# Only half a's state prepared ahead of layer 0, half b's preparation inserted in the first steps of the loops

## The chip, the cores and the metric

One Trainium2 chip; the kernel runs as one program on 8 of its cores, each with its own data and no exchange between them. The metric is device time in microseconds (us) of the slowest core. Engines of a core: PE (TensorE, matrix products), DVE (VectorE), ACT (ScalarE), POOL (GpSimd) and SP (SyncE, which here only issues DMAs). Each works through its own instruction list in order and meets the others at semaphores.

## What is computed

Two sequences of 1024 tokens, 128 features. Each core computes the whole attention stack for one sequence and outputs 256 of its tokens, with the expert gate for these 256.

```python
xn = _layernorm(x, axis=-1)
# 8 layers, on all 1024 tokens of the sequence
for i in range(B):
    residual = x
    Q = _feature_map(jnp.einsum('nsd,hdk->nshk', x, Wq[i]) + bq[i])   # elu(x) + 1
    Kf = _feature_map(jnp.einsum('nsd,hdk->nshk', x, Wk[i]) + bk[i])
    V = jnp.einsum('nsd,hdk->nshk', x, Wv[i]) + bv[i]
    KV = jnp.sum(Kf * V, axis=1)
    sumK = jnp.sum(Kf, axis=1)
    Z = 1.0 / (Q * sumK[:, None] + 1e-06)
    att = (Q * KV[:, None] * Z).reshape(n, s, H * K)
    y = jax.nn.gelu(att @ Wo[i] + bo[i])
    x = _layer_norm(y + residual, ln1_s[i], ln1_b[i])
    residual = x
    h = jax.nn.gelu(jax.nn.gelu(x @ W1[i] + b1[i]) @ W2[i] + b2[i])
    x = _layer_norm(h + residual, ln2_s[i], ln2_b[i])
# beside it: 32 experts, the best 4 per token, and a shared one, of xn
out = x_in + s * _silu(ffn(xn))
```

## The kernel before

The 1024 tokens of the sequence lie in the free dimension, features in the 128 partitions, in two halves of 512: a (tokens 0 to 511) and b. A unit of work is one of 8 column blocks of q, k or v for one half, such as `k:0_a`. PE makes it in three matmuls (`project`, L1092), since state and weights are split in an upper and a lower part, `_h` and `_l`. Behind `k` come `exp_k` on ACT (L957) and `phi_k` on DVE (L675), behind `q` come `exp_q` (ACT, L964), `curve_q` (DVE, L690), `phi_q` (DVE, L696), later `lnphi` (ACT, L969) and `tanh` (ACT, L982), behind `v` comes `kv` (DVE, L684). Then follow the output projection (`out`, L1147), normalisations and the two-step MLP.

The order on each engine is written out by hand: the lists `PE_ORDER`, `ACT_ORDER`, `DVE_ORDER` and `POOL_ORDER`, one cycle each per layer, which `steps` yields. Step numbers below count from the first step of layer 0. PE's begin k:0_a, q:0_a, q:1_a, q:2_a, q:3_a, k:1_a, q:4_a, k:2_a, v:0_a, q:5_a, v:1_a, q:6_a, k:3_a. ACT's begin exp_k:0_a, exp_q:0_a, exp_q:1_a, exp_q:2_a, exp_q:3_a, exp_k:1_a, exp_q:4_a, exp_k:2_a, exp_q:5_a, lnphi:0_a, exp_q:6_a, lnphi:1_a, exp_k:3_a. DVE's begin phi_k:0_a, curve_q:0_a, phi_q:0_a, curve_q:1_a, curve_q:2_a, phi_q:1_a, phi_q:2_a, phi_k:1_a, curve_q:3_a, curve_q:4_a, phi_q:3_a, phi_k:2_a, phi_q:4_a, curve_q:5_a, kv:0_a, phi_q:5_a, curve_q:6_a, phi_k:3_a.

Ahead of these cycles stands the opening. SP loads x in two halves, then weights. DVE takes statistics of both halves (`statistics`, L530), ACT guesses the inverse root (`guess_rstd`, L903), DVE corrects it and normalises four 128-token blocks a half (`normalise`, L542; blocks at L552). PE transposes the blocks (L1122) into one PSUM bank per half. ACT copies a bank to `state_h` (`state_upper_part`, L919), DVE makes `state_l` (`state_lower_part`, L563), ACT copies the state itself (`state_copy`, L923). ACT makes the upper part and the scaled copy of each half of the key weights (a "piece"; `upper_key_weights`, L910), and the upper part of each value piece (L915), POOL subtracts for the lower parts (`split_by_quarters`, L1031), DVE does both for the query pieces (`split_query_weights`, L555). Before the first transposes and between the two halves PE runs filler matmuls (`keep_busy`, L1112; `WARM` gives how many calls). Some items are inserted ahead of a step of the cycle: the dictionaries `late_opening` of DVE and ACT.

What ties the orders together in the first steps: q:4_a needs the second query piece; k:4_a and v:4_a the second key and value pieces; v:0_a's bank is half a's turned bank and waits for its copies, q:6_a's bank is half b's and waits for `state_copy(1)` and `state_lower_part(1)`.

The SP queue goes on with load_up(1), which waits for POOL's split of the first MLP weight (`up_split`), then layer 1's pieces, the expert weights w13, and per layer wo, the MLP weights, the expert weights' columns (`load_spread`) and the next layer's pieces.

Of the kernel before, what the change touches and what calls it, by code (L numbers as in the profile page):

```python
# [27 lines left out]
P = 128  # L28
# [26 lines left out]
def recurrent_attention_gated_by_experts(nc: bass.Bass, t: dict, out: bass.AP):  # L55
    _, TB, D = t["x"].shape
# [17 lines left out]
    with ExitStack() as whole:  # L74
# [68 lines left out]
        with ExitStack() as c:  # L143
# [50 lines left out]
            WARM = (10, 4)  # L194
# [240 lines left out]
            def _(sp):  # L435
# [18 lines left out]
                for m in (1, 0, 2):  # L454
                    for g in range(2):
                        load_projection(sp, 0, m, g)
# [21 lines left out]
                for layer in range(1, LAYERS):  # L478
# [7 lines left out]
                    if layer < LAST:  # L486
                        sp.wait_ge(up_split, layer + 1)
                        load_up(sp, layer + 1)
# [4 lines left out]
                    if layer >= FIRST_WEIGHTED:  # L493
                        load_spread(PER_LAYER * (layer - FIRST_WEIGHTED))
                    if layer < LAST:
# [12 lines left out]
            def _(v):  # L508
# [134 lines left out]
                statistics(0)  # L643
                bias_tables()
                statistics(1)
                normalise(0)
                normalise(1)
                state_lower_part(0)
                split_query_weights(0)
                late_opening = {3: (split_query_weights, 1), 6: (state_lower_part, 1)}  # L650
# [4 lines left out]
                for at_step, (kind, layer, h, b) in enumerate(steps(DVE_ORDER, DVE_LAST)):  # L655
                    if at_step in late_opening:
                        opening, which = late_opening[at_step]
                        opening(which)

# [232 lines left out]
            def _(sc):  # L892
# [7 lines left out]
                sc.dma_start(table_f[:, :, :, :], t["table_f"]).then_inc(table_f_in, 16)  # L900
# [31 lines left out]
                guess_rstd(1)  # L932
                state_upper_part(0)
                state_upper_part(1)
                upper_key_weights(1)
# [4 lines left out]
                late_opening = {2: (state_copy, 0), 3: (own_copy,), 4: (upper_value_weights, 1), 6: (state_copy, 1)}  # L940
# [89 lines left out]
            def _(pool):  # L1030
# [23 lines left out]
                for g in range(2):  # L1054
                    pool.wait_ge(w_upper[1][g], 1)
                    split_by_quarters(w_l[1][g], raw[1][g], w_h[1][g]).then_inc(w_split[1][g], 1)
                for g in range(2):
                    pool.wait_ge(w_upper[2][g], 1)
                    split_by_quarters(w_l[2][g], raw[2][g], w_h[2][g]).then_inc(w_split[2][g], 1)
# [31 lines left out]
            def _(pe):  # L1091
# [27 lines left out]
                for k in range(2):  # L1119
                    for block_ in range(TB // 2):  # L1120
                        pe.wait_ge(opened, mark[f"normed{k * TB // 2 + block_}"])
# [190 lines left out]
```

## Time and profile before

| | us |
|---|---|
| runs before | 592.78, 604.10, 604.03 (median 604.03) |
| profiled execution, device time | 592.79 |
| its span, slowest core (core 2) | 591.1 |
| spans of the 8 cores | 588.5 to 591.1 |
| granted TensorE clock, mean of each core | 0.990 to 0.996 of full speed |
| busy: PE, DVE, ACT, POOL | 549.5, 499.7, 518.8, 80.2 |

The profile is of one execution on the slowest core, if no other is named; times count from that core's first instruction. A row of the timeline gives the start, the duration, the engine, the line of the kernel, the operation, the tile written and those read, and how many instructions were merged; in brackets stands how long the engine was idle before it, and what released it. Names are the program's without their numbers, so `w<-w` of the opening is the normalisation of x, which lies in the same memory as the expert weights.

### The profile page before, as it was taken

How to read it: one execution, taken by the hardware profiler on the slowest of the kernel's cores; microseconds unless marked ns; L12 is line 12 of the kernel's file. 1: busy time of each engine (PE TensorE's matmuls, PEld its weight loads, DVE VectorE, ACT ScalarE, POOL GpSimd, SP SyncE). 2: the span in 40 equal slices, each digit the busy share in tenths (PEclk: the TensorE clock that was granted, in tenths of full speed). 3: DMA queues.
4: the chain of work that ended last, by engine and by line, in shares of the span. 5: the costliest groups of instructions: out<-in, count | busy, mean ns of one | idle time of the engine just before them, and what ended most of it. 6: DMA issues, size and time to landing. Idle time of an engine off the chain costs nothing.

```text
span 591.1 us, 7431 instructions; the slowest of 8 cores (588.5 to 591.1 us)
## 1 busy us (share of the span) xinstructions
PE 549.5 (93%) x1950; PEld 354.9 (60%) x1950; DVE 499.7 (85%) x1296; ACT 518.8 (88%) x795; POOL 80.2 (14%) x149
## 2 busy tenths in 40 slices
PE   5899998999989999899998999989999899999985
PEld 5575445764557645576455764657746577465873
DVE  6899589995799958999589995899958999589962
ACT  2799888899988999889998899988999889998584
POOL 2500013001230011200113001130010300104000
PEclk7999999999999999999999999999999999999998
DMA  7260005000032000500005000050000510030000
GB/s 221 58 225 22 16 0 143 2 18 19 0 65 108 18 18 2 140 30 19 18 1 167 4 19 18 1 139 32 17 20 1 125 45 0 2 120 18 2 0 11
DMA packets 15610, 27.79 MB, mean 47 GB/s; under 512 B 2320, under 2 KB 4816, under 8 KB 15312
## 3 DMA queue, kind: packets, MB, share of 16 engines
q1 hardware_dynamic: 15424, 27.21, 15.9%
q8 instruction: 16, 0.26, 0.2%
q14 instruction: 26, 0.21, 0.1%
q10 hardware_dynamic: 144, 0.10, 0.1%
HBM read 27.14 MB, written 0.16 MB: 46 GB/s over the span
## 4 chain that ended last, share of the span: by engine, by line
DVE 46%; PE 29%; issue 15%; ACT 9%; DMA 1%; DVEq 0%; ACTq 0%
PE bank L1147 14%; DVE phi_k L675 11%; DVE query L696 8%; DVE phi_k L684 7%; DVE query L690 4%; ACT L897 2%; PE bank L1218 2%; DVE state L828 2%; PE bank L1176 1%; PE bank L1206 1%; ACT query L982 1%; PE bank L1200 1%; PE bank L1196 1%; PE bank L1188 1%; PE bank L1197 1%
## 5 line engine op out<-in xcount | busy, mean ns | idle before, releaser
L1147 PE MATMUL bank<-query,wo_scaled 128*128 128x512 f32 (+1 forms) x240 | 107.3, 583 | 2.5 <-issue 2.0
L957 ACT ACTIVATE phi_k<-bank,bias_k_steps 128x512 int32<-128x512 f32 x128 | 87.4, 692 | 24.6 <-PE bank L1110 24.3
L897 ACT ACT_TABLE_LOAD x76 | 97.5, 1283 | 1.4
L675 DVE SCALAR_TENSOR_TENSOR phi_k<-bank,bias_k,phi_k 128x512 f32<-128x512 f32 x128 | 93.7, 745 | 2.7 <-ACT phi_k L957 2.7
L964 ACT ACTIVATE query<-bank,table_f 128x512 f32<-128x512 f32 (+1 forms) x120 | 79.3, 674 | 11.2 <-PE bank L1110 10.4
L696 DVE SCALAR_TENSOR_TENSOR query<-bank,bias_q,query 128x512 f32<-128x512 f32 (+1 forms) x120 | 85.5, 727 | 0.2
L684 DVE CUSTOM_DVE_ANT_0 phi_k<-phi_k,bank 128x512 f32<-128x512 f32 x128 | 85.0, 682 | 0.0
L1147 PEld LDWEIGHTS bank<-query,wo_scaled 128*128 128x128 f32 x240 | 44.2, 190 | 50.9 <-issue 38.7
L982 ACT ACTIVATE query<-query,half_ln_c 128x512 f32<-128x512 f32 (+1 forms) x120 | 74.3, 696 | 0.4 <-DVE half_ln_c L711 0.3
L969 ACT ACTIVATE query<-query 128x512 f32<-128x512 f32 (+1 forms) x120 | 69.9, 614 | 0.1
L1104 PE MATMUL bank<-state_h,wk_h 128*128 128x512 f32 x128 | 53.1, 415 | 11.1 <-DVE state_h L847 6.9
L1033 POOL TENSOR_TENSOR wv_l<-raw_v,wv_h 128x128 fp32r<-128x128 f32 x64 | 37.3, 618 | 160.2 <-DVE wv_h L864 159.7
L1104 PE MATMUL bank<-state_h,wq_h 128*128 128x512 f32 (+1 forms) x120 | 47.3, 394 | 7.0 <-ACT y L1022 5.2
L828 DVE SCALAR_TENSOR_TENSOR mid<-bank,table_g,y 128x512 f32<-128x512 f32 (+1 forms) x15 | 11.0, 733 | 50.2 <-ACT y L1027 50.2
L1206 PE MATMUL bank<-hidden,ff 128*128 128x512 f32 (+1 forms) x120 | 53.4, 578 | 0.0
L1110 PE MATMUL bank<-state_l,wk_h 128*128 128x512 f32 x128 | 51.6, 403 | 0.9
L1104 PE MATMUL bank<-state_h,wv_h 128*128 128x512 f32 x128 | 51.8, 405 | 0.6
L1105 PE MATMUL bank<-state_h,wk_l 128*128 128x512 f32 x128 | 50.8, 397 | 0.0
L1105 PE MATMUL bank<-state_h,wv_l 128*128 128x512 f32 x128 | 50.6, 395 | 0.0
L1110 PE MATMUL bank<-state_l,wv_h 128*128 128x512 f32 x128 | 50.6, 395 | 0.0
L690 DVE TENSOR_SCALAR query<-query 128x512 int32<-128x512 f32 (+1 forms) x120 | 50.1, 419 | 0.0
L1085 POOL TENSOR_TENSOR wo_scaled_sum<-wo_scaled 128x512 f32<-128x512 f32 x7 | 9.0, 1281 | 284.3 <-DVE wo_scaled L736 284.3
(178 smaller groups left out, 1011.1 us busy)
## 6 DMA issues: line engine op xcount, KB each, us to landing
raw_k<-in_wqkv SPq DMA_DIRECT2D x16, 256.0 KB, 6.1
raw_q<-in_wqkv SPq DMA_DIRECT2D x16, 256.0 KB, 6.8
raw_v<-in_wqkv SPq DMA_DIRECT2D x16, 256.0 KB, 6.5
wo<-in_wo SPq DMA_DIRECT2D x16, 256.0 KB, 2.7
w<-in_w SPq DMA_DIRECT2D x1, 2176.0 KB, 12.8
up<-in_ff SPq DMA_DIRECT2D x8, 256.0 KB, 3.1
ff<-in_ff SPq DMA_DIRECT2D x8, 256.0 KB, 6.7
spread<-weight_columns SPq DMA_DIRECT2D x10, 192.0 KB, 4.9
```

The costliest lines, as they stand in the source:

```text
L675: v.scalar_tensor_tensor(out=place, in0=bank_of("k", b, h)[:, :], scalar=bias_k1[:, layer, b:b + 1], in1=place.bitcast(I32), op0=ALU.add, ...
L684: v.tensor_tensor_reduce(place[:, :], place[:, :], bank_of("v", b, h)[:, :], 1.0, 0.0, ALU.mult, ALU.add, part_kv[:, h, b:b + 1]).then_inc ...
L690: v.tensor_scalar(place.bitcast(I32), place, 1.0, Q_STEPS, ALU.min, ALU.mult)\
L696: v.scalar_tensor_tensor(out=place, in0=bank_of("q", b, h)[:, 0:n], scalar=bias_q1[:, layer, b:b + 1], in1=place.bitcast(I32), op0=ALU.add ...
L897: sc.preload_act_table_set(name)
L957: sc.activation(phi_k[u % RING_K][:, :].bitcast(I32), bank_of("k", b, h)[:, :], ACT.Exp, scale=1.0 / K_STEPS, bias=bias_k_steps[:, layer, ...
L964: sc.activation(query[u % RING_Q][:, 0:n], bank_of("q", b, h)[:, 0:n], ACT.Exp, scale=1.0 / Q_STEPS, bias=table_f[:, layer, 0, b:b + 1]).t ...
L982: sc.activation(query[u % RING_Q][:, 0:n], query[u % RING_Q][:, 0:n], ACT.Tanh, scale=0.5, bias=half_c[:, b:b + 1]).then_inc(tanh_done, 1)
L1104: pe.matmul(o, w_h[m][g][:, cols], state_h[:, at], start=True, stop=False)
L1105: pe.matmul(o, w_l[m][g][:, cols], state_h[:, at], start=False, stop=False)
L1110: pe.matmul(o, w_h[m][g][:, cols], state_l[:, at], start=False, stop=True).then_inc(ready, 1)
L1147: pe.matmul(bank_of(kind, 0, h)[:, 0:n], wg[:, b, :], query[u % RING_Q][:, 0:n], start=(b == 0), stop=(b == CB - 1)).then_inc(out_done[h], 1)
```

## The change

Ahead of the first steps of layer 0 only half a's state is made. On DVE `normalise(0)` comes directly behind `statistics(0)`, and `normalise(1)`, `split_query_weights(1)` and `state_lower_part(1)` are inserted ahead of steps 4, 8 and 12, each followed by a wait on DVE's own results. On ACT `guess_rstd(1)`, the second key piece, `state_copy(0)`, `own_copy`, `state_upper_part(1)`, the second value piece and `state_copy(1)` go ahead of steps 1, 2, 3, 4, 6, 8 and 10. On PE half b's transposes (`turn(1)`) go ahead of step 8, v:0_a. The filler is 36 calls ahead of half a's transposes and 14 behind them, where it was 10 and 4. SP loads table_f itself behind x (ACT did), and the first pieces in the order k0, v0, q0, k1, v1, q1; POOL splits them as k0, v0, k1, v1. In later layers SP issues the spread columns ahead of the MLP weight.

```diff
-            WARM = (10, 4)
+            WARM = (36, 14)
+            TURN_STEP = 8
...
-                for m in (1, 0, 2):
-                    for g in range(2):
+                sp.dma_start(table_f[:, :, :, :], t["table_f"]).then_inc(table_f_in, 16)
+                for g in range(2):
+                    for m in (1, 2, 0):
                         load_projection(sp, 0, m, g)
...
-                    if layer < LAST:
-                        sp.wait_ge(up_split, layer + 1)
-                        load_up(sp, layer + 1)
                     if layer == FIRST_WEIGHTED:
                         sp.wait_ge(columns_done, 1)
                         sp.dma_start(columns, cw_t[:, :]).then_inc(columns_out, 16)
                         sp.wait_ge(columns_out, 16)
                     if layer >= FIRST_WEIGHTED:
                         load_spread(PER_LAYER * (layer - FIRST_WEIGHTED))
+                    if layer < LAST:
+                        sp.wait_ge(up_split, layer + 1)
+                        load_up(sp, layer + 1)
...
                 split_centres()
                 statistics(0)
+                normalise(0)
                 bias_tables()
+                split_query_weights(0)
+                state_lower_part(0)
                 statistics(1)
-                normalise(0)
-                normalise(1)
-                state_lower_part(0)
-                split_query_weights(0)
-                late_opening = {3: (split_query_weights, 1), 6: (state_lower_part, 1)}
+                late_opening = {4: (normalise, 1), 8: (split_query_weights, 1), 12: (state_lower_part, 1)}
...
                         opening(which)
+                        v.wait_ge(opened, n_opened[0])
...
-                sc.dma_start(table_f[:, :, :, :], t["table_f"]).then_inc(table_f_in, 16)
...
                 guess_rstd(0)
                 upper_key_weights(0)
-                guess_rstd(1)
                 state_upper_part(0)
-                state_upper_part(1)
-                upper_key_weights(1)
                 upper_value_weights(0)
...
-                late_opening = {2: (state_copy, 0), 3: (own_copy,), 4: (upper_value_weights, 1), 6: (state_copy, 1)}
+                late_opening = {1: (guess_rstd, 1), 2: (upper_key_weights, 1), 3: (state_copy, 0), 4: (own_copy,),
+                                6: (state_upper_part, 1), 8: (upper_value_weights, 1), 10: (state_copy, 1)}
...
                 for g in range(2):
-                    pool.wait_ge(w_upper[1][g], 1)
-                    split_by_quarters(w_l[1][g], raw[1][g], w_h[1][g]).then_inc(w_split[1][g], 1)
-                for g in range(2):
-                    pool.wait_ge(w_upper[2][g], 1)
-                    split_by_quarters(w_l[2][g], raw[2][g], w_h[2][g]).then_inc(w_split[2][g], 1)
+                    for m in (1, 2):
+                        pool.wait_ge(w_upper[m][g], 1)
+                        split_by_quarters(w_l[m][g], raw[m][g], w_h[m][g]).then_inc(w_split[m][g], 1)
...
                 keep_busy(WARM[0])
-                for k in range(2):
-                    for block_ in range(TB // 2):
-                        pe.wait_ge(opened, mark[f"normed{k * TB // 2 + block_}"])
-                        ins = pe.transpose(turn_ps[k][:, block_ * P:(block_ + 1) * P], xn[:, k * TB // 2 + block_, :], ident[:, :])
+                def turn(k):
+
+                    for j in range(k * TB // 2, (k + 1) * TB // 2):
+                        pe.wait_ge(opened, mark[f"normed{j}"])
+                        ins = pe.transpose(turn_ps[k][:, j % (TB // 2) * P:(j % (TB // 2) + 1) * P], xn[:, j, :], ident[:, :])
                     ins.then_inc(turned, 1)
-                    if k == 0:
-                        keep_busy(WARM[1])
-
-                for fill in steps(PE_ORDER, PE_LAST):
+
+                turn(0)
+                keep_busy(WARM[1])
+                for at_step, fill in enumerate(steps(PE_ORDER, PE_LAST)):
+                    if at_step == TURN_STEP:
+                        turn(1)
```

## Rows read from the trace of the kernel before

**Rows 1.** Timeline of DVE, first phi_k, on core 1 and on core 2.
```profile
core 1 of [0, 1, 2, 3, 4, 5, 6, 7], span 588.5 us
14.85 0.75 DVE L675 SCALAR_TENSOR_TENSOR phi_k<-bank,bias_k,phi_k 128x512 f32<-128x512 f32 x1 [1.77 <-ACT phi_k L957]
core 2 of [0, 1, 2, 3, 4, 5, 6, 7], span 591.1 us
17.11 0.75 DVE L675 SCALAR_TENSOR_TENSOR phi_k<-bank,bias_k,phi_k 128x512 f32<-128x512 f32 x1 [2.71 <-ACT phi_k L957]
```

**Rows 2.** Busy time by stretch, core 2, layer 0's projections; PEclk 1.00 is full.
```profile
core 2: us, PE busy (x) PEld busy (x) DVE busy (x) ACT busy (x) POOL busy (x), PEclk, DMA share, GB/s
20.00:25.00 5.00, 3.17 (x13) 2.15 (x13) 5.00 (x10) 2.91 (x5) 4.84 (x9) 1.00 0.00 0
```

**Rows 3.** Timeline of PE in the opening, first row of core 0, others of core 2.
```profile
2.57 4.63 PE L1115 MATMUL bank<-average 128*128 128x128 f32 x20 [2.57 <-POOL tie L1050]
...
2.58 3.83 PE L1115 MATMUL bank<-average 128*128 128x128 f32 x20 [2.58 <-POOL tie L1050]
11.45 1.91 PE L1115 MATMUL bank<-average 128*128 128x128 f32 x8
13.15 1.06 PE L1122 MATMUL bank<-ident,w 128*128 128x128 f32 x4
13.87 0.78 PE L1104 MATMUL bank<-state_h,wk_h 128*128 128x512 f32 x1
16.15 0.39 PE L1104 MATMUL bank<-state_h,wq_h 128*128 128x512 f32 x1
16.85 0.40 PE L1104 MATMUL bank<-state_h,wq_h 128*128 128x512 f32 x1
```

**Rows 4.** Timeline of ACT in the opening, core 2.
```profile
7.01 0.21 ACT L906 ACTIVATE ln_var_x<-var 128x4 f32<-128x4 f32 x1 [4.49 <-DVE var L540]
14.25 0.60 ACT L921 ACTIVATE state_h<-bank 128x512 fp32r<-128x512 f32 x1 [1.96 <-PE bank L1122]
14.74 0.62 ACT L912 ACTIVATE wk_h<-raw_k 128x512 fp32r<-128x512 f32 x1
16.30 0.68 ACT L957 ACTIVATE phi_k<-bank,bias_k_steps 128x512 int32<-128x512 f32 x1
```

**Rows 5.** Timeline of DVE in layer 0's first steps, core 2.
```profile
19.09 0.72 DVE L557 TENSOR_SCALAR wq_h<-raw_q 128x512 fp32r<-128x512 f32 x1
20.46 1.28 DVE L690 TENSOR_SCALAR query<-query 128x512 int32<-128x512 f32 x2
27.20 0.41 DVE L690 TENSOR_SCALAR query<-query 128x512 int32<-128x512 f32 x1
29.13 0.74 DVE L675 SCALAR_TENSOR_TENSOR phi_k<-bank,bias_k,phi_k 128x512 f32<-128x512 f32 x1
```

**Rows 6.** Timeline of DVE in the opening, the two normalisations of core 0.
```profile
8.31 1.72 DVE L552 TENSOR_SCALAR w<-w,moments,rstd 128x128 f32<-128x128 f32 x4
9.95 0.15 DVE L546 TENSOR_TENSOR corr<-rstd 128x4 f32<-128x4 f32 x1
10.53 1.12 DVE L552 TENSOR_SCALAR w<-w,moments,rstd 128x128 f32<-128x128 f32 x4
```

**Rows 7.** Busy time of core 2 ahead of its transposes; timeline of PE, core 5.
```profile
8.50:10.40 1.90, 0.00 (x0) 0.00 (x0) 1.76 (x8) 0.41 (x2) 1.70 (x4) 0.58 1.03 337
...
9.61 1.24 PE L1122 MATMUL bank<-ident,w 128*128 128x128 f32 x4 [3.18 <-DVE w L552]
```

**Rows 8.** SP's timeline and waits, landing of the pieces, their next reader; core 2.
```profile
25.03 0.33 SPq L139 DMA_DIRECT2D up<-in_ff  x1
SPq L139 <- POOL up_l L1033: 209.3, 7, 35.1
DMA to landing us min/median/max: 3.6/6.5/8.1
59.79 0.56 DVE L870 TENSOR_SCALAR wq_h<-raw_q 128x512 fp32r<-128x512 f32 x1
```

## The prediction

> **What bounds the kernel now.** I read first the span and the start of DVE's first phi_k, the first work that needs the state, on two cores. On core 1 that start is at 14.85 us of a span of 588.5, on core 2, the slowest, at 17.11 of 591.1 [rows 1]. The rest of the span is 573.65 and 573.99 us. So what comes after this start takes the same time on both, and a microsecond won or lost in the opening reaches the end whole. The slowest core is the one that starts last.
>
> Next, a stretch of layer 0's projections: from 20 to 25 us DVE works 5.00 of 5.00 us while PE works 3.17 [rows 2]. There DVE is the bound, and what is added to it, or what it waits for, is paid whole.
>
> Then the timeline of the opening on core 2. PE runs its second filler from 11.45 us, turns half b from 13.15 and starts k:0_a at 13.87 [rows 3]. ACT does not go to exp_k:0_a when these matmuls end: from 14.25 it makes half b's state_h, two copies for the second key piece and one for the value piece, and comes to exp_k:0_a at 16.30 [rows 4]. That is what the change takes out of the way.
>
> **Part 1, what stands ahead of the first phi_k after the change.** Half b's transposes, its state_h and the second key piece (on ACT 0.5 us for each copy, three of them from 14.74 to 16.30 [rows 4]) leave this path. Half a's norms are no later than before: table_f now goes ahead of the weights on SP, but x is still first. What takes their place is the filler on PE. A filler call is two of the 128x128 records. At half clock (1.2 GHz) 8 records take 1.91 us on core 2: (1.91 - 0.42) / 7 = 0.213 us a record, 0.43 a call; core 0's whole first burst of 20 ran at that pace, to 7.2 us [rows 3]. At full clock (2.4 GHz) I take half of that, 0.213 a call. Core 2's first 20 records end 0.8 us sooner than core 0's, so about 7 of them ran at full clock and it rose at about 5.3 us [rows 3]; core 0's rose later than 7.2.
>
> The first burst is now 36 calls, and PE can't turn half a before it ends. If the clock rises at 5.3, (5.3 - 2.57) / 0.43 = 6.3 calls are done by then, the other 29.7 take 6.3 us, and the burst ends at 11.6. With a rise at 7.2 the same sum gives 12.6, with 8.5 it gives 13.2, and with none 2.57 + 36 x 0.43 = 18.1. The slowest of eight cores counts, and two cores differ by 2 us or more, so I take 8.5: 13.2. Then come four transposes at full clock (half of the 0.72 us from 13.15 to 13.87 [rows 3], and a start: 0.45) and 14 calls (3.0), and k:0_a starts at 16.65. At full clock a unit of three matmuls takes 0.70 (16.15 to 16.85 [rows 3]) and its last one ends 0.2 later; so ACT starts exp_k:0_a at 17.5, and DVE phi_k 0.81 behind it (16.30 to 17.11 [rows 4, 1]): 18.3. Core 2 had 17.11. So the opening costs 1.2 us. Bounds: a gain of 0.4 (a rise at 5.3 on all cores), and a loss of some 9 (never at full clock; as each core shown rose while it was busy, I leave that out of the range).
>
> **Part 2, DVE's loop.** Before, phi_k:3_a, the 18th step, starts at 29.13, 12.0 us after the first, with no hole between [rows 5, 1]. After, with the first at 18.3: ACT has guess_rstd(1) at 18.1 (two small ones of 0.21 [rows 4], 0.35), exp_q:0_a to 19.1, the second key piece (two at 0.52), exp_q:1_a 20.0 to 20.7, state_copy, exp_q:2_a, own_copy, exp_q:3_a, exp_k:1_a to 23.2. DVE waits 0.15 us for the first exp_q and 0.55 for the second, has curve_q:1_a done at 21.1, and then normalise(1). Its three small ones take 0.58 (9.95 to 10.53 [rows 6]), its four blocks 1.12 alone and 1.72 beside GpSimd's split, as on core 0 [rows 6], and its new wait 0.1: 1.8 to 2.4. GpSimd's split of the second key piece falls on part of it, so I take 2.1. The Trainium skill says in "GPSIMD Engine Reference", section 8, Key points, that GpSimd shares its SBUF interfaces with VectorE and contends with its two-port and two-input instructions. By that rule all of the step would be at the dearer figure, and the sum 0.3 us more; the two rows of core 0 agree with it in direction.
>
> So normalise(1) ends at 23.2. curve_q:2_a, phi_q:1_a, phi_q:2_a and phi_k:1_a reach 25.6, and split_query(1) 26.8 (1.2; it had 1.37 from 19.09 to 20.46 beside GpSimd [rows 5]). Only now may PE do q:4_a. It has had nothing since k:1_a ended at about 21.2, 5.6 us, as all that stands behind q:4_a in its order waits too, turn(1) among it. On core 2 the granted clock fell when PE stood from 6.4 to 10.4 (0.58 over 8.5 to 10.4), and on core 5 the transposes after 3.18 idle us took 1.24 [rows 7], the half-clock size. So I take half clock: q:4_a's matmuls 1.6 us (twice 0.70, and 0.2), k:2_a from 28.2 for 1.3, turn(1) from 29.4 to 30.5 (1.10, as from 13.15 to ACT's 14.25 [rows 3, 4]). ACT in its order has state_upper(1) ahead of exp_q:4_a: 30.5 to 31.0, then exp_q:4_a to 31.7. DVE was done with curve_q:3_a at 27.15 and its next is curve_q:4_a; phi_k:2_a and all else queue behind. It stands for 4.6 us. The Trainium skill, "TensorE: Matmul & The Clock Gate", in "Why this matters for your kernels", advises against idle gaps between bursts of matmuls, since they drop the clock. That rule speaks against this order; by it the sum is the one made here, and with the clock up it would be rival (a)'s.
>
> From 31.75: curve_q:4_a, phi_q:3_a, phi_k:2_a and state_lower(1) reach 34.1. PE meanwhile waits at q:6_a for state_copy(1), 34.15 to 34.7. q:6_a and k:3_a then give exp_q:6_a at 35.7, a lnphi, and exp_k:3_a from 36.8 to 37.5. DVE starts phi_k:3_a at 37.55, after 0.7 us of waiting for it. So 12.0 us have become 19.25, +7.2: 0.7 for the first two waits, 2.1 normalise(1), 4.6 the stall, 0.7 the last wait, less 0.9 for GpSimd's splits, which mostly run outside this stretch now (two curve_q had 1.28 us beside them, one has 0.41 without [rows 5]). Behind this point the old order runs on at DVE's pace. Bounds: 4.5 (clock up, normalise at 1.8) and 9 (a half-clock q:6_a and k:3_a too).
>
> **Part 3, what I cost at nothing.** SP waits for up_split with load_up(1), at 25.03 before [rows 8]; GpSimd gets the second value piece some 12 us later, so that load, layer 1's six pieces and w13 behind it go from 25 to about 37. The first reader is the copy of a query piece at 59.79, and a piece lands in at most 8.1 us [rows 8]: 40.2 + 8.1 leaves 11 us of cover; past it each us late is a us. v:4_a, which needs the split value piece, is far behind in PE's order. In the later layers the spread load moves ahead of load_up on SP, whose 7 waits for up_l's split are 209.3 us long; the issue of the spread falls into them [rows 8]. I put at most 1 us on it either way.
>
> **Sum.** The profiled execution took 592.79 us with its span of 591.1. With 1.2 and 7.2, in all 8.4, it is 601.2. The three runs shown are 592.78, 604.10 and 604.03: the profiled one is at their low level, their median 11.3 above. I give 601 for the low level, and the range reaches over the upper.
>
> **Rivals.**
> (a) The clock stays up while PE stands. For it: in rows 2 PE has holes at a clock of 1.00; against it: rows 7. Then q:4_a, k:2_a and turn(1) take 0.7, 0.7 and 0.65, exp_q:4_a ends at 30.2 and DVE stands 3.1 instead of 4.6: 599.7.
> (b) The opening pays, and it is not slower. The mechanism: half b's turn goes through in PE's holes and DVE never stands at curve_q:4_a. With all 50 calls at full clock phi_k starts at 2.57 + 7.7 + 0.45 + 3.0 + 0.9 + 0.8 = 15.4, and normalise(1) less the contention is added: -1.7 + 2.1 - 0.9 = -0.5, so 592. At that start the point is where all of DVE's waits together come to 0.5 us, and with phi_k at 18.3 no stall is short enough. Against it: the orders force the chain split_query(1), q:4_a, turn(1), state_upper(1), exp_q:4_a.
> (c) PE stays at half clock far into the loop, never busy enough. A unit takes 1.40 instead of 0.70; with six units before DVE has a backlog, 6 x 0.70 = 4.2 more: 605.4.
> (d) The moves leave all as it was, since x's arrival and not the order bounds the opening: 593. Against it: rows 4, where ACT is at half b's work when k:0_a is ready.
>
> **Chances.** My forecast 0.57, (a) 0.16, (b) and (d) together 0.12, (c) 0.15. The forecast's own range is 598 to 605. 8 in 10, with the upper level of the runs shown (601 + 11.3 = 612), is 597 to 612. A measurement of this kernel tells some 2%, 12 us, from no change. Slower by that needs 604.7, which (c) reaches and the forecast's upper end touches: 0.16. Faster needs 581, which no case gives: 0.02. Same 0.82.
>
> **What would show it.** PE's first burst ending between 11.6 and 13.2 with every transpose behind it; DVE's first phi_k at 16.7 to 18.3; normalise(1)'s blocks in the loop; DVE idle for 3 to 5 us ahead of its fifth curve_q, with ACT as the releaser, and a granted clock of 0.5 there; the span less the start of phi_k:3_a as before (562.0). It is wrong if DVE has no such hole, or if the later layers take another time than before.

## The result, and the profile after

| | before | after |
|---|---|---|
| median of the runs | 598.42 (592.78 to 604.10) | 613.41 (612.24 to 613.63) |
| profiled execution, device time | 592.79 | 612.24 |
| its span, slowest core | 591.1 (core 2) | 610.5 (core 0) |
| busy: PE, DVE | 549.5, 499.7 | 574.2, 502.5 |

The changed kernel is slower: ratio 1.0344, 95% interval 1.0319 to 1.0369. This ratio sets it against the two faster executions of before (592.8) alone, without the two at 604, and so is larger than that of the medians. I had forecast 601, with 612 as the end of the range. The spans by core, from the list of cores of the profiled execution after the change, show that two things are in this number:

```profile
core: us from the first to the last instruction, mean granted TensorE clock
core 0: 610.5 us, clock 0.942
core 1: 610.3 us, clock 0.942
core 2: 599.7 us, clock 0.990
core 3: 601.7 us, clock 0.989
core 4: 600.2 us, clock 0.990
...
```

Six cores take 599.7 to 601.7, where all eight took 588.5 to 591.1 before. Cores 0 and 1 take 10 us more than these six, at a lower mean clock. In the three other executions timed here, 8, 6 and 6 cores had a clock of 0.942 to 0.943 and spans of 610.6 to 611.9.

**The first thing: the opening and the first steps.** Core 4, one of the six that kept their clock ("undisturbed" below), is read first. PE's timeline (start, duration, engine, line, operation, tiles, count, idle time and releaser):

```profile
2.57 10.84 PE L1112 MATMUL bank<-average 128*128 128x128 f32 x72 [2.57 <-POOL tie L1049]
13.25 0.60 PE L1120 MATMUL bank<-ident,w 128*128 128x128 f32 x4
13.69 3.29 PE L1112 MATMUL bank<-average 128*128 128x128 f32 x28
16.73 0.48 PE L1101 MATMUL bank<-state_h,wk_h 128*128 128x512 f32 x1
...
27.32 0.79 PE L1101 MATMUL bank<-state_h,wq_h 128*128 128x512 f32 x1 [5.66 <-DVE wq_l L561]
28.76 0.63 PE L1101 MATMUL bank<-state_h,wk_h 128*128 128x512 f32 x1
30.04 1.06 PE L1120 MATMUL bank<-ident,w 128*128 128x128 f32 x4
```

The 72 records of the first burst end at 13.41, k:0_a starts at 16.73, where [rows 3] had 13.87. Then PE stands for 5.66 us ahead of q:4_a, released by the lower part of the second query piece. The same core by windows (per stretch: busy time and count of PE, PEld, DVE, ACT, POOL, then the granted clock, the DMA share and GB/s) shows the clock fall in this stand and be low behind it:

```profile
24.00:27.00 3.00, 0.00 (x0) 0.00 (x0) 2.97 (x7) 0.00 (x0) 0.00 (x0) 0.66 0.00 0
27.00:31.00 4.00, 3.68 (x11) 3.00 (x12) 0.60 (x2) 0.00 (x0) 0.00 (x0) 0.50 0.01 2
31.00:40.00 9.00, 7.19 (x30) 5.48 (x30) 7.30 (x15) 7.26 (x13) 4.03 (x9) 0.95 0.13 39
```

DVE's and ACT's timelines of that core:

```profile
17.79 0.69 ACT L956 ACTIVATE phi_k<-bank,bias_k_steps 128x512 int32<-128x512 f32 x1 [2.79 <-PE bank L1107]
...
31.14 0.60 ACT L922 ACTIVATE state_h<-bank 128x512 fp32r<-128x512 f32 x1 [7.64 <-PE bank L1120]
31.63 0.68 ACT L963 ACTIVATE query<-bank,table_f 128x512 f32<-128x512 f32 x1
```

```profile
18.61 0.75 DVE L677 SCALAR_TENSOR_TENSOR phi_k<-bank,bias_k,phi_k 128x512 f32<-128x512 f32 x1 [1.80 <-ACT phi_k L956]
...
21.04 0.62 DVE L692 TENSOR_SCALAR query<-query 128x512 int32<-128x512 f32 x1 [0.40 <-ACT query L963]
...
22.64 1.11 DVE L554 TENSOR_SCALAR w<-w,moments,rstd 128x128 f32<-128x128 f32 x4
...
27.18 0.42 DVE L692 TENSOR_SCALAR query<-query 128x512 int32<-128x512 f32 x1
32.34 0.43 DVE L692 TENSOR_SCALAR query<-query 128x512 int32<-128x512 f32 x1 [4.74 <-ACT query L963]
...
38.21 0.75 DVE L677 SCALAR_TENSOR_TENSOR phi_k<-bank,bias_k,phi_k 128x512 f32<-128x512 f32 x1 [0.33 <-ACT phi_k L956]
```

The first phi_k is at 18.61, phi_k:3_a at 38.21; on core 2, the slowest before, they were at 17.11 and 29.13 [rows 1, 5]. The span less 38.21 is 561.99, and on core 2 before it was 591.1 - 29.13 = 561.97. So against that core all that the change did to core 4 lies ahead of 38.21 us, 9.1 us of it: 1.5 ahead of the first phi_k and 7.6 behind it.

**The second thing: two cores lose 11.6 us later.** On core 0 phi_k:3_a starts at 36.95, sooner than on core 4. But its span less that is 573.55. DVE's row for it, and core 0 by windows, columns as above:

```profile
36.95 0.75 DVE L677 SCALAR_TENSOR_TENSOR phi_k<-bank,bias_k,phi_k 128x512 f32<-128x512 f32 x1 [0.32 <-ACT phi_k L956]
...
36.00:38.00 2.00, 2.00 (x11) 1.59 (x10) 1.68 (x5) 1.69 (x4) 0.35 (x1) 1.00 0.29 25
38.00:40.00 2.00, 2.00 (x10) 1.64 (x9) 1.99 (x6) 2.00 (x5) 0.00 (x0) 0.88 1.26 310
...
46.00:150.00 104.00, 101.78 (x315) 66.42 (x314) 89.04 (x254) 88.69 (x136) 10.14 (x16) 0.81 0.16 46
150.00:195.00 45.00, 44.12 (x119) 25.19 (x118) 30.39 (x58) 37.61 (x52) 8.85 (x15) 0.81 0.22 63
195.00:205.00 10.00, 10.00 (x43) 7.93 (x43) 10.00 (x27) 8.64 (x16) 0.00 (x0) 0.95 0.00 0
205.00:500.00 295.00, 282.41 (x976) 178.34 (x975) 257.03 (x634) 272.07 (x409) 37.78 (x60) 1.00 0.15 42
```

The granted clock is at full until 38 us, then at 0.81, neither of the two levels, 1.2 and 2.4 GHz, and full again from about 198. From 205 to 500 PE does the work that core 2 did before, in the same time; the same stretches of core 2 before the change:

```profile
150.00:195.00 45.00, 42.37 (x156) 28.46 (x156) 40.66 (x95) 39.73 (x60) 8.05 (x12) 1.00 0.21 57
205.00:500.00 295.00, 282.70 (x981) 179.29 (x980) 256.96 (x636) 272.10 (x409) 37.80 (x60) 1.00 0.15 41
```

With 0.81, PE becomes the bound of this part of the kernel. Of the chain that ended last, the page gives after the change:

```profile
PE 47%; DVE 34%; issue 12%; ACT 6%; DVEq 0%; POOL 0%; ACTq 0%; POOLq 0%
```

and before it DVE had 46% of it and PE 29%.

### The profile page after: what moved, and what is told of

Read it like the earlier page. It is cut to its first block, busy times and chain, and to the rows that moved or that the text cites. A ratio compares the mean times of both kernels' runs of the same rounds, so it can differ in the third digit from the quotient of the medians.

```text
span 610.5 us, 7578 instructions; the slowest of 8 cores (599.7 to 610.5 us)
## 1 busy us (share of the span) xinstructions
PE 574.2 (94%) x2022; PEld 377.0 (62%) x2022; DVE 502.5 (82%) x1296; ACT 519.5 (85%) x795; POOL 78.5 (13%) x149
## 4 chain that ended last, share of the span: by engine, by line
PE 47%; DVE 34%; issue 12%; ACT 6%; DVEq 0%; POOL 0%; ACTq 0%; POOLq 0%
PE bank L1147 17%; DVE phi_k L677 8%; DVE query L698 5%; DVE phi_k L686 5%; PE bank L1101 5%; PE bank L1107 4%; PE bank L1102 4%; DVE query L692 3%; PE bank L1206 3%; PE bank L1112 2%; PE bank L1218 2%; ACT L899 2%; PE bank L1176 2%; PE bank L1188 1%; PE bank L1200 1%
## 5 line engine op out<-in xcount | busy, mean ns | idle before, releaser
L1147 PE MATMUL bank<-query,wo_scaled 128*128 128x512 f32 (+1 forms) x240 | 113.1, 611 | 1.6 <-issue 1.5
L956 ACT ACTIVATE phi_k<-bank,bias_k_steps 128x512 int32<-128x512 f32 x128 | 87.3, 691 | 29.4 <-PE bank L1107 28.4
L1147 PEld LDWEIGHTS bank<-query,wo_scaled 128*128 128x128 f32 x240 | 46.3, 198 | 52.8 <-issue 43.3
L1101 PE MATMUL bank<-state_h,wq_h 128*128 128x512 f32 (+1 forms) x120 | 48.7, 406 | 13.1 <-DVE wq_l L561 5.7
L1032 POOL TENSOR_TENSOR wv_l<-raw_v,wv_h 128x128 fp32r<-128x128 f32 x64 | 35.7, 592 | 179.1 <-DVE wv_h L866 165.7
L1206 PE MATMUL bank<-hidden,ff 128*128 128x512 f32 (+1 forms) x120 | 56.5, 606 | 0.0
L1101 PE MATMUL bank<-state_h,wv_h 128*128 128x512 f32 x128 | 53.1, 415 | 0.4
L1107 PE MATMUL bank<-state_l,wq_h 128*128 128x512 f32 (+1 forms) x120 | 48.0, 400 | 0.0
## 6 DMA issues: line engine op xcount, KB each, us to landing
w<-in_w SPq DMA_DIRECT2D x1, 2176.0 KB, 13.2
```

What stands on the lines that cost most here:

```text
L956: sc.activation(phi_k[u % RING_K][:, :].bitcast(I32), bank_of("k", b, h)[:, :], ACT.Exp, scale=1.0 / K_STEPS, bias=bias_k_steps[:, layer, ...
L1101: pe.matmul(o, w_h[m][g][:, cols], state_h[:, at], start=True, stop=False)
L1107: pe.matmul(o, w_h[m][g][:, cols], state_l[:, at], start=False, stop=True).then_inc(ready, 1)
L1147: pe.matmul(bank_of(kind, 0, h)[:, 0:n], wg[:, b, :], query[u % RING_Q][:, 0:n], start=(b == 0), stop=(b == CB - 1)).then_inc(out_done[h], 1)
L1206: ins = pe.matmul(bank_of(kind, 0, h)[:, 0:width(layer)], ff2[:, b, :], hidden[:, b, tokens(layer, h)], start=(b == 0), stop=(b == FB - 1))
```

## The experiments

The question from the first experiment on was why the 0.81 comes so often now. For it three explanations stood against each other: the long filler burst (theory A); the stand of PE in the loop, behind which all eight cores start again at half clock, within 1.3 us of each other (q:4_a at 26.19 to 27.52, each counted from its own core's first instruction; theory B); and chance, an unlucky set of executions (theory C, or D where it is one chip at one time). Below, "U" is the median span of the cores that kept their clock, and "0.81 in 5 of 6" counts executions with at least one core whose mean clock was under 0.96. All kernels of one set of four ran on one chip beside the kernel before.

### First set: each part of the suspicion alone

**Small filler in the changed kernel.**

```diff
-            WARM = (36, 14)
+            WARM = (10, 4)
```

> The changed kernel with the filler of the kernel before (10 calls and 4, in place of 36 and 14). In the profile of the changed kernel, cores 2 to 7 have spans of 599.7 to 601.7 us, as forecast, but cores 0 and 1 have 610.5 and 610.3 with a granted clock of 0.81 from about 38.7 to 197 us. Theory A: the filler (100 records of PE on all eight cores at once) brings the 0.81 clock. Then without it the clock of every core has a mean near 0.99 in every run, and the first phi_k comes at about 14.5 instead of 17.5 to 18.8: 596 to 598. Theory B: the hole of PE and DVE (DVE idle for 4.74 us) and the joint start behind it bring it. Then here, where the hole stays, the 0.81 clock is there as often as in the changed kernel and the time is 607 to 611. Theory C: it comes by chance, and as often as with the kernel before: some runs at each level.

Median 609.07; the one execution without 0.81 took 598.78; U 595.1; 0.81 in 5 of 6. On core 6 DVE has its first phi_k at 13.32 and the stall stays, 4.75 us:

```profile
13.32 0.75 DVE L677 SCALAR_TENSOR_TENSOR phi_k<-bank,bias_k,phi_k 128x512 f32<-128x512 f32 x1 [0.73 <-ACT phi_k L956]
...
27.08 0.43 DVE L692 TENSOR_SCALAR query<-query 128x512 int32<-128x512 f32 x1 [4.75 <-ACT query L963]
```

So the filler's 36 added calls cost 4.8 us of the undisturbed cores (599.9 against 595.1), and the 0.81 comes without them.

**Big filler in the kernel before.** `WARM = (36, 14)`, nothing else.

> The kernel before with the filler of the changed one (36 calls and 14), nothing else. Both halves are still turned ahead of layer 0, and there is no hole. The burst ends at 11.7 to 13.6 instead of 6.4 to 7.2, so the first phi_k comes at about 19 to 20.5 and all cores gain 2.5 to 4 us on their spans of before. Theory A (filler brings the 0.81 clock): a mean clock of 0.94 on most cores in most runs and 605 to 608. Theory B (the hole brings it): mean clocks near 0.99 and 594 to 597, in no fewer runs than with the kernel before. Theory C (chance): as the kernel before, at both levels.

Median 606.75; 595.28 and 596.47 without 0.81; U 593.6; 0.81 in 4 of 6. The big filler costs the undisturbed cores 3.5 us in the old order: the kernel before had a U of 590.1 beside it.

**The turn two steps sooner**, `TURN_STEP = 6` in the changed kernel: half b's transposes stand ahead of q:4_a.

> The changed kernel with turn(1) ahead of step 6 (q:4_a) on PE instead of step 8, so that ACT's state_upper(1), which stands ahead of exp_q:4_a, does not wait for q:4_a and k:2_a. normalise(1) ends at about 23.8, so state_h of half b is there by 25 and exp_q:4_a waits for q:4_a alone (27.3 to 28.9 at half clock, less if PE is kept awake). My account of the opening: DVE's hole ahead of its fifth curve_q shrinks from 4.74 to 2.3 to 2.7 us and the undisturbed cores' spans from 600 to about 597.5. Theory A (filler): the 0.81 clock as in the changed kernel, 608 to 610. Theory B (hole): it may come less often, as PE stands for two shorter times instead of one of 5.66 us. Theory C: at both levels.

Median 612.46; 601.04 without 0.81; U 598.1; 0.81 in 6 of 7. The stall at the fifth curve_q falls to 2.12 us on core 1, but the waits behind it grow to 0.5 to 1.0, so 1.8 us of U are won and not 2.6:

```profile
28.57 0.43 DVE L692 TENSOR_SCALAR query<-query 128x512 int32<-128x512 f32 x1 [2.12 <-ACT query L963]
```

**The changed kernel again, unedited.**

> The changed kernel unaltered, for the share of cores that show the 0.81 clock, beside the kernel before on the same chip. All theories: as on its first chip, 612 to 614 in nearly every run, with mean clocks of 0.94 on two or more cores, and about 600 where none has it. If it is chance and not the change, some of its runs come out at 600 to 602.

Median 613.39; 603.47 without 0.81; U 599.9; 0.81 in 5 of 6. The kernel before, beside these four, had it in 4 of 11. So an execution of the changed kernel can be free of it, and then takes 603.5.

### Second set: the stand taken away, and put in elsewhere

**No stand, small filler.** PE's q:4_a is let through sooner by making the second query piece first:

```diff
-            WARM = (36, 14)
+            WARM = (10, 4)
...
-                late_opening = {4: (normalise, 1), 8: (split_query_weights, 1), 12: (state_lower_part, 1)}
+                late_opening = {3: (split_query_weights, 1), 4: (normalise, 1), 12: (state_lower_part, 1)}
...
-                                6: (state_upper_part, 1), 8: (upper_value_weights, 1), 10: (state_copy, 1)}
+                                7: (upper_value_weights, 1), 8: (state_upper_part, 1), 10: (state_copy, 1)}
```

> The changed kernel with half b's work inserted so that DVE has no hole: split_query(1) ahead of DVE's step 3 (not 8), normalise(1) at 4, and on ACT state_upper(1) ahead of step 8 (not 6) with the second value piece at 7, so that exp_q:4_a waits for q:4_a alone; filler 10 and 4. My account of the opening: with the small filler the first phi_k came at 13.3 to 13.7 and phi_k:3_a at 33.0 to 33.3 with a hole of 4.4 to 4.75 us; without the hole and the late waits phi_k:3_a comes at about 27.5 to 28.5, and the undisturbed cores' spans are 589.5 to 591, as before the change or 1 less. On the 0.81 clock: if the hole brings it (theory B), it is as rare as with the kernel before (2 of 4 and 3 of 11 executions there at about 604, one at 641); if any early use of PE by all cores does (A), or chance (C), as often as in the experiments with hole or filler (5 of 6 and 4 of 6).

Median 595.24, ratio 1.0032 (1.0022 to 1.0042) without the 0.81; U 591.9, above the 589.5 to 591 that I expected; 0.81 in 4 of 12. phi_k:3_a of core 1, the earliest, is at 27.99 us; on the others it comes up to 29.55, and four of them have 563.4 to 563.5 behind it where core 1 has 562.1:

```profile
13.10 0.75 DVE L677 SCALAR_TENSOR_TENSOR phi_k<-bank,bias_k,phi_k 128x512 f32<-128x512 f32 x1 [0.31 <-ACT phi_k L956]
...
27.99 0.75 DVE L677 SCALAR_TENSOR_TENSOR phi_k<-bank,bias_k,phi_k 128x512 f32<-128x512 f32 x1 [0.67 <-ACT phi_k L956]
```

**No stand, big filler.** The same order with `WARM = (36, 14)`.

> The same without the hole, but with the filler of the changed kernel (36 and 14): the fourth corner of hole by filler. First phi_k at 17.5 to 18.8, phi_k:3_a at 32 to 33, undisturbed spans 594 to 595.5. Theory A (filler brings the 0.81 clock): in most executions, about 606. Theory B (hole): no more often than with the kernel before.

Median 599.12, ratio 1.0113 (1.0097 to 1.013); U 596.8, also above what I expected (594 to 595.5); 0.81 in 0 of 5. The big filler again costs 4.9 us of U; the order, against the changed kernel, wins 3.1. With the burst in and the stand out, no execution has the 0.81, but only five were made.

**A stand in the kernel before.**

```diff
-                late_opening = {3: (split_query_weights, 1), 6: (state_lower_part, 1)}
+                late_opening = {6: (state_lower_part, 1), 8: (split_query_weights, 1)}
```

> The kernel before with split_query(1) ahead of DVE's step 8 instead of 3, nothing else: PE then has nothing between k:1_a and q:4_a for about 4.5 us, its clock falls, and DVE waits 2 to 2.5 us for exp_q:4_a. My account: undisturbed spans 591.5 to 593 (before 590 to 591.5). Theory B (the hole and the joint start behind it bring the 0.81 clock): it comes in most executions, as with the change. Theory A (filler) and C: as with the kernel before.

Median 596.77, ratio 1.0063 (1.0049 to 1.0077); U 593.1; 0.81 in 1 of 5. PE's stand is there and q:4_a's first matmul takes the 0.80 us of half clock, but DVE waits for 1.87 us only at this point (and for another 1.07 us in three shorter waits up to phi_k:3_a):

```profile
23.65 0.80 PE L1104 MATMUL bank<-state_h,wq_h 128*128 128x512 f32 x1 [3.88 <-DVE wq_l L559]
...
26.06 0.43 DVE L690 TENSOR_SCALAR query<-query 128x512 int32<-128x512 f32 x1 [1.87 <-ACT query L964]
```

This speaks against theory B, though weakly: a stand of 3.9 us with a fall of the clock brought the 0.81 in 1 of 5 executions, beside 2 of 17 of the kernel before.

**The stand filled.** PE computes on filler while it would stand; nothing else moves:

```diff
+                    if at_step == 6:
+                        keep_busy(24)
```

> The changed kernel with 24 more filler calls on PE ahead of q:4_a (5.1 us at full clock, into half b's still unused bank): they fill most of PE's idle 5.66 us. DVE's hole stays, but if the half clock behind the idle time is what makes it 4.74 us and not 3.1, it shrinks to 3.0 to 3.3 and the undisturbed spans from 600 to 598.4. Theory B in the form that PE's idle time and load step count: the 0.81 clock gets rarer. Theory A (filler): it comes at least as often, 9 of 10 and more.

Median 603.20, ratio 1.0167 (1.0153 to 1.018); U 599.6; 0.81 in 0 of 4. Core 4:

```profile
21.75 5.52 PE L1112 MATMUL bank<-average 128*128 128x128 f32 x48
27.58 0.50 PE L1101 MATMUL bank<-state_h,wq_h 128*128 128x512 f32 x1 [0.32 <-DVE wq_l L561]
...
29.09 0.60 PE L1120 MATMUL bank<-ident,w 128*128 128x128 f32 x4
```

```profile
30.93 0.43 DVE L692 TENSOR_SCALAR query<-query 128x512 int32<-128x512 f32 x1 [3.07 <-ACT query L963]
...
36.79 0.75 DVE L677 SCALAR_TENSOR_TENSOR phi_k<-bank,bias_k,phi_k 128x512 f32<-128x512 f32 x1 [0.32 <-ACT phi_k L956]
```

With the clock up, the transposes take 0.60 us where they took 1.06, and DVE's stall is 3.07 where it was 4.74. These are the figures of rival (a), 0.65 and 3.1: the half clock is worth 1.7 us of the stall, the chain of orders the other 3.1.

Little of this reaches the end: U is 599.6, where the changed kernel had 599.9 and I expected 598.4. Cores 0, 1, 4 and 6 end at 598.5 to 598.7, with 561.7 to 561.9 behind phi_k:3_a. The other four have 563.5 to 565.0 behind it, and in their windows the clock falls a little later instead, behind PE's next stand of 2.2 us (ahead of q:6_a, released by ACT's state copy). Core 5:

```profile
32.00:36.00 4.00, 2.86 (x8) 2.26 (x9) 3.60 (x7) 2.67 (x5) 3.27 (x8) 0.75 0.00 0
36.00:40.00 4.00, 4.00 (x16) 3.20 (x15) 2.57 (x6) 2.30 (x6) 0.00 (x0) 0.82 0.91 189
```

Core 4 has 1.00 in both.

But the kernel before, beside this set, had the 0.81 in only 2 of 17. So the zeros of this set could have been the chip's.

### Third set: pairs on one chip, against chance

**The changed kernel a third time; the stand filled a second time** (edits as above).

> The changed kernel again, now in one session with the filled hole, so that the shares of executions with the 0.81 clock can be set side by side: it had them in 9 of 10 executions, the version with the filled hole in 0 of 4, but in another session, in which the kernel before too had fewer (2 of 17 against 4 of 11). Theory B (PE's idle 5.66 us and the load step behind it bring the 0.81 clock): nearly every execution again, about 612 to 614. Theory D (the session, not the kernel): few, and the median near 603.

> The changed kernel with PE's idle time filled by 24 calls ahead of q:4_a, in the same session. Theory B: no or one execution with the 0.81 clock, 602 to 603.5. Theory D: as often as the changed kernel beside it.

The changed kernel: 0.81 in 4 of 7, and its three executions without it take 603.56, 603.56 and 603.80, ratio 1.0182 (1.0165 to 1.0199). In two of the four some cores had a mean clock of 0.81 to 0.83 over the whole span, and the time was 649.61 and 656.61. With the stand filled: median 601.91, ratio 1.0157 (1.0143 to 1.0171), U 599.5, 0.81 in 0 of 6.

**The big filler in the kernel before, again.**

> The kernel before with the filler of 36 and 14, in the same session. It had the 0.81 clock in 4 of 6 executions without any hole of that size. Theory A (the filler does it): 4 to 6 of 6 again, about 607. Theory B: at most one. Theory D: as often as the others beside it. Without the 0.81 clock 595 to 596.5.

Median 596.21, ratio 1.005 (1.0035 to 1.0065); U 593.5; 0.81 in 2 of 6. With the first set that makes 6 of 12.

**The old order on SP in the changed kernel.**

```diff
+                    if layer < LAST:
+                        sp.wait_ge(up_split, layer + 1)
+                        load_up(sp, layer + 1)
                     if layer == FIRST_WEIGHTED:
...
-                    if layer < LAST:
-                        sp.wait_ge(up_split, layer + 1)
-                        load_up(sp, layer + 1)
```

> The changed kernel with only SP's order of the later layers as before (load_up ahead of the spread columns). I costed this part of the change at nothing: the undisturbed cores' spans should be 599.5 to 602 as with the change, and the time from the first phi_k to the end the same within 0.5 us. For the 0.81 clock, which starts at about 40 us, well ahead of the first of these loads, it should be one more sample of the changed kernel under every theory.

Median 613.25; ratio of the executions without 0.81 1.0182 (1.0162 to 1.0202), the changed kernel's own; U 599.9; 0.81 in 4 of 6. Core 4's phi_k:3_a is at 36.99 in a span of 598.8, 561.8 behind it. SP's order is worth nothing, in time or in the clock.

In this set the kernels with the stand had the 0.81 in 8 of 13 executions, the one without it in 0 of 6. If all 19 were alike, six drawn from them would all be without it in 11 x 10 x 9 x 8 x 7 x 6 / (19 x 18 x 17 x 16 x 15 x 14) = 1.7% of draws.

### Fourth set: how much stand it takes, and a better version

**Small filler, again, and with the stand filled** (22 calls ahead of step 6).

> The changed kernel with the small filler again, hole as it is, beside the one with the hole filled. Theory B: 4 or more of 6 executions with the 0.81 clock, about 609, as in the first session (5 of 6). Without it 598 to 599.

> The changed kernel with the small filler (10 and 4) and the idle time ahead of q:4_a filled by 22 calls. Theory B (PE's idle time and the step behind it bring the 0.81 clock): at most one execution with it, 597 to 598, and DVE's hole 3.1 instead of 4.4 to 4.75. If the filled version was spared for another reason (its long first burst), it comes as with the small filler alone.

Small filler: median 608.28, U 595.2, 0.81 in 4 of 6, PE's stand 5.50 us on core 2. With the stand filled: median 599.05, ratio 1.0083 (1.0064 to 1.0102), U 594.7, 0.81 in 2 of 6, DVE's stall 3.06.

**The stand half filled**: `keep_busy(10)` instead of 24.

> The changed kernel with only 10 filler calls ahead of q:4_a, which leave about 3.5 us of PE's 5.66 us idle. If the clock falls in that rest, q:4_a is slow again on most cores and DVE's hole stays near 4.5; then theory B expects the 0.81 clock as with the change, or somewhat rarer. If the clock stays up, the hole is 3.1 and the 0.81 clock rare.

Median 612.64; 602.41 to 603.31 without the 0.81; U 599.4; 0.81 in 4 of 7. On core 1 PE still stands for 3.43 us, and DVE's stall, 3.86 to 4.58 us over the cores (4.07 on this one), lies between 3.07 and 4.75:

```profile
27.08 0.50 PE L1101 MATMUL bank<-state_h,wq_h 128*128 128x512 f32 x1 [3.43 <-DVE wq_l L561]
```

**Half b prepared in the time in which the engines wait.** Normalise(1) goes into DVE's wait ahead of the first phi_k, the turn ahead of PE's third step, the second query piece where the kernel before had it, and the filler is short:

```diff
-            WARM = (36, 14)
-            TURN_STEP = 8
+            WARM = (16, 1)
+            TURN_STEP = 3
...
+                statistics(1)
                 bias_tables()
-                split_query_weights(0)
                 state_lower_part(0)
-                statistics(1)
-                late_opening = {4: (normalise, 1), 8: (split_query_weights, 1), 12: (state_lower_part, 1)}
+                split_query_weights(0)
+                normalise(1)
+                late_opening = {3: (split_query_weights, 1), 7: (state_lower_part, 1)}
...
+                guess_rstd(1)
...
-                late_opening = {1: (guess_rstd, 1), 2: (upper_key_weights, 1), 3: (state_copy, 0), 4: (own_copy,),
-                                6: (state_upper_part, 1), 8: (upper_value_weights, 1), 10: (state_copy, 1)}
+                late_opening = {2: (state_copy, 0), 3: (own_copy,), 5: (state_upper_part, 1), 6: (upper_key_weights, 1),
+                                8: (upper_value_weights, 1), 9: (state_copy, 1)}
```

> A version meant to keep the idea and lose its costs: half b is normalised by DVE ahead of the loop, in the time in which it waits for exp_k:0_a anyway, PE turns it ahead of its step 3, split_query(1) is back at step 3 and state_lower(1) at 7, ACT makes state_upper(1) and the second key piece ahead of steps 5 and 6, and the filler is 16 calls and 1. My account: first phi_k at about 14.2 on the slowest cores (17.1 before) and phi_k:3_a 12.0 to 12.5 us behind it: spans of 588 to 589.5 where the clock is full, a ratio of 0.995 to 0.998. Theory B: no hole on PE, so the 0.81 clock no more often than with the kernel before.

Median 590.81 (590.14 to 591.82), ratio 0.9959 (0.9946 to 0.9973); U 587.9; 0.81 in 0 of 6. It is faster than both kernels, by 0.4% of the one before, with the interval clear of 1. On core 5 the four blocks of half b end at 14.13, before the first phi_k at 14.17, and phi_k:3_a is at 25.67, 11.5 us behind it with no wait of DVE in front:

```profile
12.92 1.21 DVE L554 TENSOR_SCALAR w<-w,moments,rstd 128x128 f32<-128x128 f32 x4
14.17 0.75 DVE L678 SCALAR_TENSOR_TENSOR phi_k<-bank,bias_k,phi_k 128x512 f32<-128x512 f32 x1
...
25.67 0.74 DVE L678 SCALAR_TENSOR_TENSOR phi_k<-bank,bias_k,phi_k 128x512 f32<-128x512 f32 x1
```

### What the sets say together

| kernels | 0.81 in |
|---|---|
| before, in all comparisons | 15 of 54 |
| changed kernel | 13 of 17 |
| all with a stand in the new order (changed, small filler, turn sooner, half filled, old SP order) | 36 of 49 |
| changed kernel with the stand filled | 0 of 10 |
| small filler, stand filled | 2 of 6 |
| no stand by order: small filler, big filler | 4 of 12, 0 of 5 |
| kernel before with the big filler | 6 of 12 |
| kernel before with a stand | 1 of 5 |
| the better version | 0 of 6 |

(Of the four executions of before in the first result only the time is known; the two at 604 are counted.) That the stand raises the frequency in the new order is likely, and not certain. The only edit between 13 of 17 and 0 of 10 is filler in PE's queue, but the two ran beside each other only in the third set (4 of 7 and 0 of 6, or 8 of 13 with the old SP order counted in), and with the small filler 2 of 6 against 4 of 6 can be chance. That the filler burst is needed is refuted by 9 of 12 with the small one. How the stand does it is not shown. A stand with half clock behind it is not enough, as the kernel before with one had 1 of 5, nor is it needed, as the big filler in the old order had 6 of 12 (in its profile q:4_a's first matmul takes 0.73 to 0.80 us on cores 0, 2, 4 and 7 where it takes 0.50 on the others, so there too some cores were at a low clock then). The restarts of the kernel before with a stand lie further apart, 21.74 to 24.47 us, each counted on its own core. That a joint restart of the cores brings the 0.81 would fit this, but it is argued only: no run moved the cores' restarts against each other.

## Why the prediction was right and wrong

Its mechanism was right, and the time of a core that keeps its clock too; the time of the chip was not.

| step | forecast | undisturbed core 4 |
|---|---|---|
| first burst ends | 11.6 to 13.2 | 13.41 |
| k:0_a | 16.65 | 16.73 |
| first phi_k | 18.3 (16.7 to 18.3) | 18.61 (17.49 to 18.80 over the cores) |
| wait for the second exp_q | 0.55 | 0.40 |
| normalise(1) | 2.1 | 21.58 to 23.75: 2.2 |
| PE's stand ahead of q:4_a | 5.6 | 5.66 |
| turn(1), half clock | from 29.4, 1.10 | from 30.04, 1.06 |
| stall at curve_q:4_a | 4.6 | 4.74 |
| last wait | 0.7 | 0.33 |
| phi_k:3_a | 37.55 | 38.21 |
| rest of the span | 562.0 | 561.99 |
| load_up(1) on SP | 37 | 37.62 |

- **Part 1** holds: +1.5 for +1.2. The slowest core's burst ended at 13.61 and its first phi_k came at 18.80, 0.4 and 0.5 us past the latest that I took. The small-filler run gives the burst its price: without it the first phi_k comes at 13.09 to 13.90 us over the cores. The slowest core was at 17.11 before [rows 1], so the reordering alone wins 3.2 us in the opening, and the filler (18.80) takes that back and 1.7 more.
- **Part 2** holds: +7.6 for +7.2. The stall has the place, the releaser and the size that I gave it, and the clock over its last part is 0.50 (27 to 31 us). Normalise(1) came out at the size forecast by luck: GpSimd's split (20.50 to 22.38 us) fell on its small instructions, which took 1.06 us for my 0.58, and had ended before its four blocks, 1.11 for the 1.4 that my 2.1 allowed them. The Trainium skill, "TensorE: Matmul & The Clock Gate", in "Why this matters for your kernels", advises against idle gaps between bursts of matmuls; the trace agrees for the stall: with the stand filled it shortens from 4.74 to 3.07.
- **Part 3** holds. SP's old order gave the same rest of the span, 561.8 for 562.0.
- **A small loss that I did not have.** Core 3 has phi_k:3_a at 38.41 and a span of 601.7, 563.3 behind it, 1.3 more than core 4. Its clock is at half for one stretch of layer 0's MLP, where core 4's is at 1.00:

```profile
88.00:90.00 2.00, 2.00 (x4) 0.97 (x3) 1.20 (x4) 1.95 (x3) 0.00 (x0) 0.50 0.00 0
```

  The slowest core counts, so an execution without the 0.81 takes 603.5 and not 601. That is 10.7 more than the 592.8 of before where I had 8.4. Between the slowest cores it is 9.3 on the way to phi_k:3_a (38.41 for 29.13) and 1.3 from this; the rest lies outside the spans.
- **Rival (a)** was not the case: the windows of core 4 have 0.50. Its sum came out as a counterfactual: with the stand filled and the clock up, 3.07 us of stall and 36.79 for phi_k:3_a, 1.4 less, for the 1.5 of that rival; but U fell by 0.3 us only. **Rival (b)** fell: its condition was waits of 0.5 us in all. **Rival (c)** fell too: the clock was back at 0.95 over 31 to 40 us. **Rival (d)** fell, by 9 us.
- **The step that failed** is the last of the sum: "I give 601 for the low level, and the range reaches over the upper." I had three runs of before in front of me, two of them at 604, and read the two levels as a property of the measurement that would fall on the changed kernel as often as on the old one. So I gave the low level as the time, and computed the chance of slower, 0.16, from rival (c) alone, though 601 + 11.3 = 612 was above the 604.7 that "slower" needs. The runs show in its place that the upper level is a granted clock of 0.81 on pairs of cores from about 39 us on, that it costs 611.5 against 599.9 (the medians of the cores with and without it), 11.6 us, close to the 11.3 that I took, and that the changed kernel has it more often: 13 of 17 executions for 15 of 54. With two of three runs of before at the upper level, the likeliest time of the changed kernel's median was 612, even at an unchanged frequency. And as the range ended at that very sum, it had no room for the low level's being 603.5 and not 601; 613.41 lies 1.4 beyond it. Why the change brings the 0.81 more often stays open.

The result, then, is the sum of both: like against like the change costs 1.8% (603.6 for 592.9), and the 0.81 makes it 3.4% in the runs of the result.

## What to carry to other kernels

An item inserted in a hand-written order costs little by its own duration and much by what stands behind it on the other engines: find the chain that it closes (here split_query, q:4_a, turn, state_upper, exp_q:4_a) and put the item into a wait that exists already, as the better version did. Filler in front of real work is paid at its own length, some 0.15 us a record here (72 in 10.84), as soon as the data are there before it ends. If the runs of the kernel before lie at two levels, find out from the spans and clocks of the cores what the upper one is, and count it in the forecast as a case with its own chance.

## What the hardware did that I had not expected

- The granted clock has a value between the two levels: 0.81, on both cores of a pair (0-1, 2-3, 4-5 or 6-7), each pair by itself. In the five profiled executions that have it, it begins 39 to 44 us after the first instruction and ends some 159 us later, with PE as busy as before: core 0's clock is 0.81 up to 195 us and 1.00 from 205 on. It costs 11.6 us of 600 (573.55 behind phi_k:3_a for 561.99). The Trainium skill, "TensorE: Matmul & The Clock Gate", Part 1, tells of a peak-current limiter that takes a whole die to 13/16 once a third core runs dense matmuls, and holds it while the load lasts. 13/16 is the value here; that the whole die goes down, and stays down under load, this trace does not bear out: cores 2 and 3 of the same die kept 0.990 and 0.989.
- In single executions of every set, of the kernel before too, some cores are, by their mean clock (down to 0.812), near 0.81 for most of the span or all of it, and the time goes up to 657 us. The result above holds none of these.
